# Two query groups in two parts each: a second guard inside group 1, and a new order of TensorE's first 64 tiles

### Which function is being tuned?

```python
# layer 0: values are the entities, queries are x; layer 1: both from the normed x
scores = (Wh @ a1)[:, None] + (We @ a2)[None, :]
e = jnp.where(scores > 0, scores, 0.2 * scores)
e = jnp.where(adj > 0, e, NEG_BIG)           # adj: 4096 x 4096, int32
attention = jax.nn.softmax(e, axis=1)
h = elu(attention @ values + x)               # layer 1: elu(attention @ Wh)
x = layernorm(x + h)
```

### What was edited?

Groups 0 and 1 are both in two parts of 16 key tiles. Guards are numbered anew: 0 and 1 for group 0, 2 and 3 for group 1, 4 for group 2 and so on; `whole(n)` is the last guard of group n. The order of TensorE's work for tiles 0 to 63 is written out in `first_groups`: the guard of group 0's second part comes after the uses of tiles 0 to 7, the guard of group 2 after the use of tile 59, and each spread of u at the end of a block of eight tiles. The results of group 1's first part are kept, weighed and added as those of group 0 were. The last ten steps of the projection of the far nodes on VectorE move from tiles 42 to 54 to tiles 50 to 59. From tile 64 on the order is the one of before.

```diff
-    LATE = (0, 1, G - 1)
+    LATE = (G - 1,)
...
+    KEEP_GUARD_AT = {11: (1, None), 26: (2, 0), 40: (3, 1), 53: (None, 2)}
+    KEEP_U_OF = {16: 1, 32: 2, 48: 3}
+    KEEP_ACC_OF, KEEP_TURNED_OF = {18: 0, 34: 1, 50: 2}, {22: 0, 38: 1, 54: 2}
+    EXP_EARLY_AT = {23: 0, 55: 1}
+    KEEP_THIRD_S_AT = 61
+    GUARD_STEPS = {16: (None, 1), 32: (0, 2), 46: (1, 3), 61: (2, None)}
+    DIFFERENCE_AT, WEIGH_EARLY_AT = {20: 0, 50: 1}, {36: 0, 63: 1}
+    THIRD_GUARD_AT = 4
...
-    OTHERS_AT = (24, 26, 28, T + 10, T + 12, T + 13, T + 14, T + 16, T + 17, T + 18, T + 20, T + 21, T + 22)
+    OTHERS_AT = (24, 26, 28) + tuple(range(T + 18, T + 28))
...
+            def first_groups():
+
+                fills(0, (0, 1, 2))
+                sum_over_partitions()
+                fills(0, (3, 4, 5))
+                fills(0, (6, 7))
+                use_quad(0)
+
+                fills(8, (0, 1, 2))
+                use_quad(4)
+                guard_sums(1)
+                fills(8, (3, 4, 5))
+                counts(0)
                 turn_sums(guard_copy(1))
...
+                fills(8, (6, 7))
+                use_quad(8)
+                spread_u(1)
+
+                fills(16, (0, 1, 2))
+                use_quad(12)
+                fills(16, (3, 4, 5))
+                counts(8)
                 turn(0)
...
+                fills(16, (6, 7))
+                use_quad(16)
+
+                fills(24, (0, 1, 2))
+                guard_sums(2)
+                use_quad(20)
+                fills(24, (3, 4, 5))
+                counts(16)
+                turn_sums(guard_copy(2))
+                fills(24, (6, 7))
+                use_quad(24)
+                spread_u(2)
+
+                fills(32, (0, 1, 2))
+                use_quad(28)
+                fills(32, (3, 4, 5))
+                counts(24)
+                turn(1)
+                guard_sums(3)
+                fills(32, (6, 7))
+                use_quad(32)
+
+                fills(40, (0, 1, 2))
+                use_quad(36)
+                turn_sums(guard_copy(3))
+                fills(40, (3, 4, 5))
+                counts(32)
+                fills(40, (6, 7))
+                use_quad(40)
+                spread_u(3)
+
+                fills(48, (0, 1, 2))
+                use_quad(44)
+                fills(48, (3, 4, 5))
+                counts(40)
+                turn(2)
+                fills(48, (6, 7))
+                use_quad(48)
+
+                fills(56, (0, 1, 2))
+                use_quad(52)
+                turn_sums(den_copy(2))
+                fills(56, (3, 4, 5))
+                counts(48)
+                spread_s(2)
+                fills(56, (6, 7))
+                use_quad(56)
+                for chunk in range(CHUNKS):
+                    guard_sums(4, chunk=chunk)
+                use_quad(60)
+                turn_sums(guard_copy(4))
+                counts(56)
+                spread_u(4)
```

More of the change, by code:

```diff
@@ L258, in layer_of, with whole, group_of, bank_of @@
             return n // G
+        def whole(n):
+            return 2 * n + 1 if n < SPLITS else n + SPLITS
+        def group_of(m):
+            return m // 2 if m < 2 * SPLITS else min(m - SPLITS, G)
         def guard_of(k):
             n, jt = divmod(k, T)
[L262 to L264 removed]
+            if n < SPLITS:
+                return 2 * n + (jt >= HEAD)
+            return n + SPLITS if n < G or jt < SPLIT else LAST
         def nth(m):
[L268 removed]
+            return m + 1
         def tiles_of(m):
[L272 to L273 removed]
+            if m < 2 * SPLITS:
+                return range(HEAD) if m % 2 == 0 else range(HEAD, T)
             return range(T) if m < FIRST else range(SPLIT) if m == FIRST else range(SPLIT, T)
         def first_step(m):
[L278 to L280 removed]
+            return STEPS if m > LAST else group_of(m) * T + tiles_of(m)[0]
+        def bank_of(m):
+            return acc[(m + 1) % 2]
         def part_of(m):
[L283 removed]
+            return max(0, m - FIRST + 1)
         def queries_at(n):
@@ L351, in turned, with last_room @@
         def turned(m):
-            return acc[m % 2][:, B // 2:].rearrange("p (t f) -> p t f", t=GT)
+            return bank_of(m)[:, B // 2:].rearrange("p (t f) -> p t f", t=GT)
         def turned_den(m):
-            return acc[m % 2][:, P:P + GT] if m < LAST else score[0][:, 0:GT]
-        def last_room(m):
-            rows = attended[:, m % 2, :, :]
+            return bank_of(m)[:, P:P + GT] if m < LAST else score[0][:, 0:GT]
+        def last_room():
+            rows = attended[:, 1, :, :]
             return rows[:, :, 0:F], rows[:, :, F:]
@@ L617, in _ @@
                 attend(n - 1)
+                if n < SPLITS:
+                    weigh_early(n)
             add_rest()
@@ L770, in beside_first @@
                     keep_s(1)
-                if jt == KEEP_SUM_AT:
+                if k == KEEP_SUM_AT:
                     keep_sum()
[L773 to L782, removed]
@@ L783, in beside_first @@
-                if jt == EARLY_EXP_AT:
-                    weigh_early()
+                if k in KEEP_ACC_OF:
+                    keep_acc(KEEP_ACC_OF[k])
+                if k in KEEP_TURNED_OF:
+                    keep_attended(KEEP_TURNED_OF[k])
+                if k in KEEP_GUARD_AT:
+                    keep_sums(*KEEP_GUARD_AT[k])
+                if k in KEEP_U_OF:
+                    keep_u(KEEP_U_OF[k])
+                if k in EXP_EARLY_AT:
+                    weigh_early(EXP_EARLY_AT[k])
@@ L786, in _ @@
+                if k == KEEP_THIRD_S_AT:
+                    keep_s(2)
+                if k == SPLITS * T:
+                    keep_sums(guard=4)
+                    keep_u(4)
             keep_s(0)
             make_weights0()
-            keep_sums(guard=EARLY)
-            keep_u(EARLY)
+            keep_sums(guard=0)
+            keep_u(0)
             for k in range(STEPS):
                 n, jt = divmod(k, T)
[L792 to L797, removed]
+                if k <= SPLITS * T:
+                    beside_first(k)
@@ L798, in _ @@
                 if n > 1 and jt == (TURN_AT if n < G else LAST_ACC_AT):
-                    keep_acc(n - 1)
+                    keep_acc(whole(n - 1))
                 if n == G and jt == LAST_DEN_AT:
[L801 to L807, removed]
+                    keep_sums(den=whole(G - 1))
@@ L808, in _ @@
+                if 1 < n < G and jt == KEEP_ATTENDED_AT:
+                    keep_attended(whole(n - 1))
+                if 1 < n < G and jt == KEEP_DEN_AT:
+                    keep_sums(guard=None if n in LATE else whole(n + 1), den=whole(n - 1))
+                if n in LATE and jt == KEEP_SUMS_AT:
+                    keep_sums(guard=whole(n + 1))
                 if n >= 2 and jt == (WEIGHTS_AT if n < G else LAST_WEIGHTS_AT - 1):
@@ L832, in _ @@
                         keep_sum_T()
-                if (n == NEAR - 2 or n == G - 1) and jt == due(KEEP_S_AT, n):
+                if n == G - 1 and jt == due(KEEP_S_AT, n):
                     keep_s(n + 1)
@@ L836, in _ @@
                     keep_far_rows()
-                if 0 < n < G and jt == due(KEEP_U_AT, n):
-                    keep_u(n + 1)
+                if 1 < n < G and jt == due(KEEP_U_AT, n):
+                    keep_u(whole(n + 1))
                 exp_step(k)
@@ L939, in guard @@
             def guard(m):
-                layer, tiles = max(m, 0) // G, queries_at(max(min(m, G), 0))
-                mine_found = found_early if m == EARLY else found
+                layer, n = min(part_of(m), 1), group_of(m)
+                tiles = queries_at(n)
+                part = n < SPLITS and m != whole(n)
+                mine_found = found_early if part else found
                 per_bit, floor = span[:, layer, 4:5], span[:, layer, 6:7]
@@ L951, in guard @@
                 dve.wait_ge(guard_read, nth(m))
-                if m == 0:
+                if n < SPLITS and not part:
                     at = step(dve.tensor_tensor(found[:, :, :], found[:, :, :], found_early[:, :, :],
@@ L973, in guard @@
                 dve.wait_ge(dve_step, at)
[L974 to L978, removed]
+                if n < G - 1 and not part:
+                    if n >= 2:
+                        dve.wait_ge(rests_made, n - 1)
+                    dve.tensor_scalar(empties[:, n % 2, :], z, 1.0, 1.0 / N, ALU.is_le, ALU.mult
                                       ).then_inc(empties_made, 1)
-                if m == G - 1:
+                if n == G - 1:
                     step(dve.tensor_scalar(last_empty[:, 1, :], z, 1.0, float(N), ALU.is_le, ALU.mult))
@@ L1071, in denominators, with early_difference, weigh_early_den, den_and_guard @@
                 yield from safe_den(n, raw_dens[:, n % 2, :])
-            def early_difference():
+            def early_difference(n):
                 dve.wait_ge(dve_step, steps[0])
```

(113 more changed lines are left out.)

196 lines of the change are left out of this document (90 added, 106 removed).

### Where does the old version spend its time?

One profiled execution on the slowest core, in us unless ns is written; L12 is line 12 of the kernel. 1 busy time (PEld: TensorE's weight loads), 2 busy tenths in 40 slices (PEclk: granted clock), 3 DMA queues, 4 the chain that ended last, 5 costly groups with the idle time before them and its releaser, 6 DMA issues.

```text
span 343.9 us, 5730 instructions; the slowest of 8 cores (341.4 to 343.9 us)
## 1 busy us (share of the span) xinstructions
PE 308.1 (90%) x1954; PEld 90.7 (26%) x1954; DVE 283.0 (82%) x578; ACT 223.3 (65%) x441; POOL 143.7 (42%) x205
## 2 busy tenths in 40 slices
PE   3377789968999999999999999999999999999990
PEld 2122122322222322222232222223222222422340
DVE  3698388756988899989989998998999989889725
ACT  0035259456478688768867876886798767676730
POOL 8763001401126724862672386238227830714001
PEclk9996599998999999999999999999999999999997
DMA  7999999999999999999599689920000000000000
GB/s 156 167 176 170 176 191 172 173 190 178 166 170 173 167 178 166 159 175 165 108 164 170 125 129 186 184 56 3 0 3 0 0 2 0 4 0 0 2 0 15
DMA packets 6490, 37.95 MB, mean 110 GB/s; under 512 B 746, under 2 KB 1150, under 8 KB 2238
## 3 DMA queue, kind: packets, MB, share of 16 engines
q0 software_dynamic: 4608, 33.56, 57.8%
q1 hardware_dynamic: 1854, 4.04, 5.1%
HBM read 71.01 MB, written 0.14 MB: 207 GB/s over the span
## 4 chain that ended last, share of the span: by engine, by line
PE 45%; DMA 15%; DVE 13%; issue 11%; another core or an unknown queue 7%; ACT 4%; POOL 4%; POOLq 0%; SPq 0%; ACTq 0%; DVEq 0%
PE acc L1477 21%; PE sums L1490 10%; DMA edges<-in_adj_dram 10%; DVE score L1034 9%; PE score L1459 7%; DMA x<-in_nodes_dram 6%; PE sums L1426 3%; ACT probs L645 2%; POOL values L508 2%; PE acc L1450 1%; PE acc L1511 1%; PE acc L1426 1%; POOL edges L423 1%; DVE logs L959 0%
## 5 line engine op out<-in xcount | busy, mean ns | idle before, releaser
L1034 DVE SCALAR_TENSOR_TENSOR score<-s_row,nd_col,edges 128x512 f32<-128x512 f32 x288 | 226.4, 826 | 27.7 <-ACT probs L645 24.9
L645 ACT ACTIVATE probs<-score,d_col 128x512 f32<-128x512 f32 x288 | 182.9, 689 | 62.5 <-PE score L1459 62.4
L1477 PE MATMUL acc<-probs,values 128*64 128x512 f32 x576 | 143.4, 617 | 0.0
L1490 PE MATMUL sums<-probs,den_ones 128*9 128x512 f32 x576 | 69.3, 593 | 0.0
L1459 PE MATMUL score<-u_rows,ones_b 32*128 32x512 bf16 x288 | 52.1, 391 | 7.8 <-DVE score L1034 6.0
L1477 PEld LDWEIGHTS acc<-probs,values 128*64 128x64 f32 x576 | 35.5, 138 | 59.9 <-issue 47.4
L1459 PEld LDWEIGHTS score<-u_rows,ones_b 32*128 32x128 bf16 x288 | 13.1, 91 | 83.2 <-DVE score L1034 58.8
L423 POOL DMA_DIRECT2D edges<-in_adj_dram x32 | 18.0, 576 | 23.9 <-DVE score L1034 23.1
L514 POOL TENSOR_TENSOR stats<-stats,half_neg 128x4 f32<-128x4 f32 x7 | 9.4, 1349 | 25.2 <-DVE stats L1270 25.2
L1490 PEld LDWEIGHTS sums<-probs,den_ones 128*9 128x9 f32 x576 | 11.9, 90 | 29.7 <-issue 29.5
L506 POOL TENSOR_TENSOR values<-values,x 128x256 f32<-128x256 f32 x7 | 5.1, 729 | 30.9 <-ACT values L714 30.9
(11 more groups left out here) (225 smaller groups left out, 278.5 us busy)
## 6 DMA issues: line engine op xcount, KB each, us to landing
edges<-in_adj_dram POOLq DMA_DIRECT2D x32, 1024.0 KB, 28.9
s_row<-far_rows_dram SPq DMA_DIRECT2D x5, 256.0 KB, 5.8
values<-in_entities_dram SPq DMA_DIRECT2D x1, 1024.0 KB, 7.9
x<-in_nodes_dram SPq DMA_DIRECT2D x1, 640.0 KB, 18.9
nodes_T_sb<-in_nodes_T_dram SPq DMA_DIRECT2D x3, 128.0 KB, 12.2
x<-in_nodes_dram SPq DMA_DIRECT2D x1, 256.0 KB, 12.1
x<-in_nodes_dram SPq DMA_DIRECT2D x1, 128.0 KB, 19.1
out_dram<-values SPq DMA_DIRECT2D x1, 128.0 KB, 1.7
```

The lines of the kernel that those rows point to most:

```text
L645: nc.scalar.activation(probs[:, k % PROBS, :], score[k % BANKS][:, :], ACT.Exp, bias=d_col[:, layer_of(n), jt:jt + 1], scale=BIG).then_inc ...
L1034: dve.scalar_tensor_tensor(out=score[k % BANKS][:, :], in0=s_row[:, n % 2, :], scalar=nd8_col[:, layer_of(n), jt:jt + 1], in1=edges[:, edg ...
L1477: ins = pe.matmul(acc[m % 2][h:h + HALF, :], values[layer_of(n)][:, jt, :], probs[:, k % PROBS, :], start=k < first_step(m) + 2, stop=k >= ...
L1490: last = pe.matmul(sums[q * QUAD:q * QUAD + WINDOWS + 1, :], den_ones[:, :], probs[:, (b * QUADS + q) % PROBS, :], start=b * QUADS == firs ...
```

### How fast was the old version?

| | us |
|---|---|
| time, median of 3 runs | 347.26 (346.02 to 347.32) |
| the profiled execution: its time | 345.69 |
| its span, slowest core (core 5) | 343.9 |
| busy: TensorE, VectorE, ScalarE | 308.1, 283.0, 223.3 |

### Did it help?

The edit cost 1.5% of the run time.

The kernel after the change takes 352.91 us (352.48 to 353.17) against 347.29 us (346.02 to 347.65) before: 5.6 us more. The ratio on record is 1.0149 with a 95% interval of 1.0106 to 1.0191; the quotient of the two medians would be 1.016. It is slower, and the time lies outside the range that was given. The kernel before was run anew beside the experiments, and its median there is 346.0 or 345.56 us.

The account below looks back on a forecast made before the run. TensorE, busy almost throughout from 100 us, was taken as the bound, passing earlier gains or losses on one for one. Removed and added terms, 7.7 us each, made a draw; the forecast was set slightly faster, 346.6 us, range 343.0 to 350.5.

Parts of the forecast that it names:

- the boundary at tile 64: Boundary between groups 1 and 2, hidden before: now closed, partly filled by a turn and half a guard, costing 2 us.
- the clock: TensorE's clock, low after gaps such as those at the boundaries, could tip the draw; no size was given.
- The inner boundaries: At tiles 16, 32 and 48, a guard chain costs about 2 us each; 1.4 us paid before, so 4.6 us more.
- The gains: Removed in the first two groups: 1.7 us at the edge wait, 4 at tile 32, 2 for far nodes, together 7.7 us.
- costs ahead of tile 64: Added before tile 64: 4.6 us at tiles 16, 32 and 48, and 1.1 us for one more turn and spread.
- The restart at tile 32: At tile 32, idle, a slow quad and smaller waits, about 4 us, are replaced by a smaller stall.
- the uses pulled into the edge wait: In group 0, uses of tiles 0 to 7 fill the guard's 2.78 us wait for edges, gaining 1 to 2.5 us.
- the far-node wait moved away: VectorE's 3.05 us wait for far nodes goes, its work moved eight tiles on; TensorE gains about 2 us.
- its own sum, a draw: Over the first two groups and tile 64, 7.7 us removed equals 7.7 us added, errors 2 us each side.
- The counter-case: Each of four boundaries leaves TensorE idle 3 us, 12 us instead of 8 counted: about 351 us; slower had chance 0.32.

### Why was the prediction wrong?

**What bounds the kernel.** The prediction said that whatever the first two groups gain or lose reaches the end one for one. For the loss that held: the second half of the guard sums of group 3, which both kernels start right behind the uses of tiles 64 to 67, came 7.1 us late on average of the eight cores (122.03 us against 114.97), and the profiled execution took 7.4 us longer (353.07 against 345.69; the medians differ by 5.6). For a gain it did not hold: with the boundary at tile 64 opened fully, the same sums came 1.1 us early on average and the kernel still took 347.49 us against 345.56.

**The step that failed: the boundary at tile 64, priced at 2 us.** The prediction saw that the guard of group 2 would be closed up at the end of group 1, but took the next turn and half a guard as filling for the gap. They do not fill it. The spread of group 2's bound u now stands behind every use and count of group 1, and TensorE has nothing else ready. The turn waits for a copy of the accumulator which ScalarE has in its order behind the exponentials of tiles 64 to 67, so it adds a wait of its own, and the half guard stands behind the turn. Measured on one core, idle 1.56 us (VectorE's bound), 0.68 us (the cast of u), 1.04 us (the sixth score) and 1.12 us (that copy), 4.4 us in all. Then the granted clock falls from 1.00 to 0.50, that is from 2.4 to 1.2 GHz, and a turn, a half guard, some fills and the uses of four tiles lose 2.6 us more. The term was 7 us, not 2.

**The main cause, outright.** The closed boundary at tile 64: every use and count of group 1 is done before u of group 2 is spread. With it alone put into the kernel before, and group 1 left whole, the kernel took 352.96 us against 346.0, ratio 1.0181 (1.0128 to 1.0234), at least as much as the change's own 1.0149 (1.0106 to 1.0191). With the two-part group 1 kept and the boundary opened, the guard of group 2 summed 7 us earlier (at 97.9 us instead of 104.9 on core 0) and uses and counts left to run behind the spread of u, it took 347.49 us against 345.56, ratio 1.0044 (1.0014 to 1.0075). With the guard summed only before the uses of the last eight tiles of group 1, which left 2.5 us of idle, it took 349.9 us against 346.0, ratio 1.0103.

**The clock as a side cost.** The prediction named the clock as what could tip a draw, and left it out of the term. On the measured core the granted clock is 1.00 from 110 to 114 us, where TensorE is busy for only 1.5 of 4 us, 0.50 from 116 to 120 us, where it is busy for 3.7 of 4 us, and 1.00 again from 122 us. So 4.4 us of gaps drew 2.6 us of slow work behind them. The Trainium skill, page "TensorE: Matmul & The Clock Gate", Part 1, names half and full clock as the two states one will see, and says that "the default state is throttled, and activity releases the throttle". The trace agrees as far as it goes: its two levels are 0.50 and 1.00, and the full clock came back only when TensorE had been at work again.

**The inner boundaries, priced at about 2 us each.** Near in size at two of them: 0.82 + 0.68 us at tile 16 and 1.38 + 0.68 us at tile 32. At tile 48 it was 0.68 us, and there the releaser was VectorE's score. What was missed is that slow work can follow the gap at tile 32 as well: the uses of four tiles behind it took 3.2 to 3.6 us instead of 1.94 on four of eight cores after the change.

**The gains, priced at 7.7 us against 5.7 us of costs ahead of tile 64, so 2 us net.** Group 1's last count started 1.5 us ahead on average of the eight cores (107.93 us against 109.39), and 1.2 us of that is work which the kernel before had already done by then, so the true lead was 0.3 us. The restart at tile 32, 4 us, was rightly sized: 2.6 us of idle and 1.3 us of slow uses on one core before, and it went. Two terms were too generous. For the uses pulled into the edge wait, 1 to 2.5 us, the size was right (1.7 us ahead at tile 32, mean of eight cores), but with that order alone the kernel took 346.2 against 346.0 us: VectorE's wait for the far nodes grew from 2.74 to 4.43 us, mean of eight cores. For the far-node wait moved away, 2 us: the wait did go, but with the same ten steps now in ten tiles running TensorE waited 3.6 us for scores between 84 and 100 us, where it had waited 1.8 us (the 0.68 us at tile 48 is among them). That the crowding is the reason was not tried alone. The forecast of 346.6 us also stood 0.7 us below its own sum, a draw, with no term for the difference.

**The counter-case.** The prediction's way to a slower end, 3 us of idle at each of four boundaries and 351 us, had the right side and the wrong shape: three boundaries stayed at 0.7 to 2.1 us, and one took 7.

### What carries over to other kernels?

When a stage boundary is moved, list for each of the first instructions behind it which engine must act first and where that engine's own order has put the step; work counts as filling only if nothing of it waits. Here the chain of turn, bound and spread is about 4 us long. In the kernel with the boundary at tile 64 opened fully, 6.3 us of almost unbroken other work lie between the turn and the spread, and TensorE did not wait for u. After the change only a count of 1.9 us lies there; the waits came to 4.4 us, and with the slow clock to 7. Before counting a gain early in a pipeline, look for the next arrival from DMA: a lead of 1.7 us ended at one at 80 us that the change did not move, and with the boundary opened fully five cores waited for the edges of group 3 until 113.5 to 114.9 us.

### What was not expected of the hardware?

Two of VectorE's tiny operations in the bound of group 2 were three times as long as elsewhere. VectorE on core 5 of the kernel after:

```profile
110.25 0.66 DVE L1026 SCALAR_TENSOR_TENSOR u_wide<-heights,s_rest 128x16 bf16<-128x16 f32 x1
110.94 0.77 DVE L1032 TENSOR_TENSOR u_wide<-u_whole,u_wide 128x16 bf16<-128x16 f32 x1
```

and GpSimd in the same moments:

```profile
110.21 0.61 POOL L489 TENSOR_TENSOR tmp_a<-value_sum,empties 128x256 f32<-128x256 f32 x1
110.90 0.72 POOL L491 TENSOR_TENSOR tmp_a<-tmp_a,x 128x256 f32<-128x256 f32 x1
```

In the bound of guard 3, for group 1's second part, the same two took 0.22 and 0.23 us, with no GpSimd operation beside them, so 1.0 us of the 1.56 us that TensorE waited for u lies here. Each ends just behind the GpSimd operation that started before it. The Trainium skill, page "SBUF — State Buffer", section "SBUF: two separate sides", says that VectorE operations with two inputs in SBUF and GpSimd operations that read SBUF take one shared port pair by an exclusive lock, so that the later one waits for the whole of the earlier. The rows of these two agree with it. Not every row does: in the same bound a VectorE operation with two inputs took its usual 0.22 us at 109.72 us, while GpSimd shows a one-input operation from 109.21 to 110.13 us.

Two runs moved the bound against GpSimd's work. With the boundary at tile 64 opened fully, the bound of group 2 came before that work, and VectorE on core 5 shows the usual lengths:

```profile
100.17 0.22 DVE L1025 SCALAR_TENSOR_TENSOR u_wide<-heights,s_rest 128x16 bf16<-128x16 f32 x1
100.43 0.23 DVE L1031 TENSOR_TENSOR u_wide<-u_whole,u_wide 128x16 bf16<-128x16 f32 x1
```

With the boundary closed in the kernel before, two other operations of the bound fell behind the start of a GpSimd operation and took 0.59 and 0.57 us, and these two took 0.21 and 0.23 us. What the 1.0 us alone is worth in the kernel's time was not measured.
